# A Mamba scan with a fused feed-forward block: sums over the scan states by accumulating DMAs and GpSimd

### Which function is being tuned?

```python
xn = layernorm(x)                                  # x: 16 x 2048 x 2048 f32
xz = xn @ W_xproj.T                                # delta_r (128), B (16), C (16)
delta = softplus(delta_r @ W_dt.T + b_dt)
dA = exp(delta[..., None] * A)                     # A = -exp(A_log), N = 16 states
Bu = delta[..., None] * B * xn[..., None]
h_t = dA_t * h_(t-1) + Bu_t                        # scan along T = 2048
y_t = sum over the 16 states of h_t * C_t          # the sum that the change is about
out = x + (y + xn * D_param) + relu(xn @ sign(up).T * us) @ sign(down).T * ds * os
```

### Which lines change?

Three things. `add_last` is gone, and `add_two` now does all additions of a step, each of 1024 elements: for scans 4 to 11 by a DMA that POOL issues, from SBUF to SBUF with `accum_op` add, from the 17th step on (in the first tile by POOL's own instruction as before), and for scans 12 to 15 by POOL's instruction always. The products have three buffers of 1024 elements where there were two, and to make room there is one buffer for x where there were two and four for Bu where there were five. The transposes of a step, the addition of x and its store stand two positions later.

```diff
-LB = 5
+LB = 4
-        w_t = sb("w_t", [128, 4 * TT], F32)
+        w_t = sb("w_t", [128, 3 * 2 * TT], F32)
-        xz = sb("xz", [128, 2 * TT], F32)
+        xz = sb("xz", [128, TT], F32)
+        s_add = [sem(f"s_add{i}") for i in range(3)]
+        def places(g):
+            s, n = divmod(g, N)
+            o = (s % 2) * 2048 + (n - 1) % 4 * TT
+            i = n // 2 % 3
+            return acc[:, o:o + 2 * TT], w_t[:, i * 2 * TT:(i + 1) * 2 * TT], i
         def after_two(g):
...
-                need(DVE, tk["w_free", n // 2 % 2])
+                need(DVE, tk.get(("w_free", i)))
             need(DVE, tk["scan", g], tk["bct", k, 2 + n // 8])
             tk["w", g] = tk["w", g - 1] = done(DVE.tensor_tensor(
-                to[:, o:o + 2 * TT], ps_h[:, a * 512:(a + 2) * 512],
+                ac if n < 4 else w, ps_h[:, a * 512:(a + 2) * 512],
                 bct[:, (15 + n) * TT:(17 + n) * TT], ALU.mult), s_dve)
         def add_two(g):
...
-            need(POOL, tk["w", g], tk.get(("add", g - 4)))
-            tk["add", g] = tk["w_free", n // 2 % 2] = done(POOL.tensor_tensor(
-                ac, ac, w_t[:, o:o + 2 * TT], ALU.add), s_pool)
-        def add_last(g):
-            s, n = divmod(g, N)
-            ac = acc[:, (s % 2) * 2048:(s % 2 + 1) * 2048]
-            need(DVE, tk["w", g], tk["add", g - 4], tk["add", g - 6])
-            tk["acc", s] = done(DVE.tensor_tensor(ac, ac, w_t[:, :], ALU.add), s_dve)
+            ac, w, i = places(g)
+            need(POOL, tk["w", g], tk["w", g - 4] if n < 8 else tk["add", g - 4])
+            if n < 12 and s >= NDC:
+                t = done(POOL.dma_start(ac, w, accum_op=ALU.add), s_add[i], 16)
+            else:
+                t = done(POOL.tensor_tensor(ac, ac, w, ALU.add), s_pool)
+            tk["add", g] = tk["w_free", i] = tk["acc", s] = t
         def load_xz(s):
...
-            need(SP, past("zs", s - 2))
+            need(SP, past("zs", s - 1))
...
-            at(p + 10, lambda s=s: load_xz(s))
-            at(p + 18, lambda s=s: z_trans(s))
-            at(p + 20.5, lambda s=s: z_add(s))
-            at(p + 22, lambda s=s: z_store(s))
+            at(p + 12, lambda s=s: load_xz(s))
+            at(p + 20, lambda s=s: z_trans(s))
+            at(p + 22.5, lambda s=s: z_add(s))
+            at(p + 24, lambda s=s: z_store(s))
...
-                if 4 <= g % N < 12:
+                if g % N > 4:
                     at(g + 0.7, lambda g=g: add_two(g))
-            if g % N == N - 1:
-                at(g + 0.5, lambda g=g: add_last(g))
```

More of the change, by code:

```diff
@@ L131, in build_nc @@
         s_bct = [sem(f"s_bct{i}") for i in range(4)]
-        s_xz = [sem("s_xz0"), sem("s_xz1")]
-        s_zs = [sem("s_zs0"), sem("s_zs1")]
+        s_xz, s_zs = sem("s_xz"), sem("s_zs")
+        s_add = [sem(f"s_add{i}") for i in range(3)]
         s_zf = [sem("s_zf0"), sem("s_zf1")]
@@ L464, in after_two @@
             a = (g - 1) % LA
-            ac = acc[:, (s % 2) * 2048:(s % 2 + 1) * 2048]
-            to = ac if n < 4 else w_t
-            o = (n - 1) % 4 * TT
+            ac, w, i = places(g)
             if n < 4:
@@ L470, in after_two @@
             else:
-                need(DVE, tk["w_free", n // 2 % 2])
+                need(DVE, tk.get(("w_free", i)))
             need(DVE, tk["scan", g], tk["bct", k, 2 + n // 8])
             tk["w", g] = tk["w", g - 1] = done(DVE.tensor_tensor(
-                to[:, o:o + 2 * TT], ps_h[:, a * 512:(a + 2) * 512],
+                ac if n < 4 else w, ps_h[:, a * 512:(a + 2) * 512],
                 bct[:, (15 + n) * TT:(17 + n) * TT], ALU.mult), s_dve)
-            if n < 4:
-                tk["w_free", n // 2 % 2] = past("acc", s - 1)
         def add_two(g):
             s, n = divmod(g, N)
-            o = (n - 1) % 4 * TT
-            ac = acc[:, (s % 2) * 2048 + o:(s % 2) * 2048 + o + 2 * TT]
-            need(POOL, tk["w", g], tk.get(("add", g - 4)))
-            tk["add", g] = tk["w_free", n // 2 % 2] = done(POOL.tensor_tensor(
-                ac, ac, w_t[:, o:o + 2 * TT], ALU.add), s_pool)
-        def add_last(g):
-            s, n = divmod(g, N)
-            ac = acc[:, (s % 2) * 2048:(s % 2 + 1) * 2048]
-            need(DVE, tk["w", g], tk["add", g - 4], tk["add", g - 6])
-            tk["acc", s] = done(DVE.tensor_tensor(ac, ac, w_t[:, :], ALU.add), s_dve)
+            ac, w, i = places(g)
+            need(POOL, tk["w", g], tk["w", g - 4] if n < 8 else tk["add", g - 4])
[4 more added lines that the diff above has]
+            tk["add", g] = tk["w_free", i] = tk["acc", s] = t
         def load_xz(s):
             k, c = divmod(s, NDC)
-            need(SP, past("zs", s - 2))
+            need(SP, past("zs", s - 1))
             tk["xz", s] = dma(
-                xz[:, (s % 2) * TT:(s % 2 + 1) * TT].rearrange("p (b c) -> p b c", b=4),
+                xz[:, :].rearrange("p (b c) -> p b c", b=4),
                 x_d[k * TT:(k + 1) * TT, c * 128:(c + 1) * 128].rearrange(
-                    "(b p) c -> p b c", p=128), s_xz[s % 2])
+                    "(b p) c -> p b c", p=128), s_xz)
         def z_trans(s):
@@ L516, in z_add @@
             need(DVE, tk["zT", s], tk["xz", s])
-            sl = xz[:, (s % 2) * TT:(s % 2 + 1) * TT]
+            sl = xz[:, :]
             tk["z_add", s] = tk["z_free"] = done(
@@ L526, in z_store @@
                     "(b p) c -> p b c", p=128),
-                xz[:, (s % 2) * TT:(s % 2 + 1) * TT].rearrange("p (b c) -> p b c", b=4),
-                s_zs[s % 2])
+                xz[:, :].rearrange("p (b c) -> p b c", b=4), s_zs)
         def unit_pos(m):
@@ L679, in build_nc @@
                 f_pos = max(p + 4.5, f_pos + 3)
-                if (f_pos - 4.8) % 16 > 10.7:
-                    f_pos += 16 - (f_pos - 4.8) % 16
+                if (f_pos - 6.8) % 16 > 10.7:
+                    f_pos += 16 - (f_pos - 6.8) % 16
                 at(f_pos, lambda s=s: f_trans(s))
@@ L701, in build_nc @@
                 fn()
-        for s in s_os:
+        for s in s_os + s_add:
             SP.wait_ge(s.h, s.n)
```

### Where does the old version spend its time?

The page is one execution under the profiler, slowest core; times in us unless marked ns, Lnnn a source line. Parts: engine busy times, 40 slices in busy tenths (PEclk is TensorE's granted clock), DMA queues, the critical chain, the costliest instruction groups (busy, mean ns, idle before and its releaser), DMA issues.

```text
span 4596.2 us, 72422 instructions; the slowest of 8 cores (4568.7 to 4596.2 us)
## 1 busy us (share of the span) xinstructions
PE 4152.3 (90%) x21120; PEld 2061.6 (45%) x21120; DVE 4159.7 (91%) x3456; ACT 2635.6 (57%) x4718; POOL 3899.7 (85%) x2716
## 2 busy tenths in 40 slices
PE   2777777789999999999999999999999999999999
PEld 1333333344544445444544455444554445544444
DVE  0788888889999999999999999999999999999997
ACT  4788766756545664455545665465544665445432
POOL 0678877789898898998989999989899998998986
PEclk8889888899999999999999999999999999999999
DMA  5888889843455334543454434543355434543343
GB/s 173 242 247 251 250 261 277 257 133 111 135 159 146 101 110 145 157 131 101 122 177 133 113 107 141 169 130 106 110 160 155 118 104 121 161 123 84 92 114 109
DMA packets 557576, 693.45 MB, mean 151 GB/s; under 512 B 102400, under 2 KB 364800, under 8 KB 552832
## 3 DMA queue, kind: packets, MB, share of 16 engines
q1 hardware_dynamic: 557184, 688.82, 51.9%
HBM read 570.98 MB, written 117.70 MB: 150 GB/s over the span
## 4 chain that ended last, share of the span: by engine, by line
DVE 29%; PE 20%; issue 19%; POOL 12%; DMA 9%; ACT 8%; DVEq 1%; SPq 1%; ACTq 0%; POOLq 0%
DVE ps_h L444 24%; PE ps_f L584 17%; DMA ld<-w 7%; POOL acc L485 6%; POOL Bu L429 5%; DVE w_t L473 3%; ACT ps_h L421 2%; PE ps_z L510 2%; ACT wr L541 1%; DVE acc L473 1%; DMA ld<-x 1%; POOL u L406 1%; ACT xnt L292 1%; PE ps_m L336 1%; ACT hid L594 1%
## 5 line engine op out<-in xcount | busy, mean ns | idle before, releaser
L429 POOL TENSOR_TENSOR Bu<-u,bct 128x512 f32<-128x512 f32 x2048 | 2573.4, 1275 | 520.7 <-DVE ps_h L444 490.2
L584 PE MATMUL ps_f<-xn,wr 128*128 128x512 bf16 x8192 | 1861.6, 386 | 186.2 <-ACT wr L541 65.5
L584 PE MATMUL ps_f<-hid,wr 128*128 128x512 bf16 x8192 | 1863.3, 387 | 129.5 <-ACT st L455 81.2
L444 DVE TENSOR_TENSOR_SCAN ps_h<-ps_h,st,Bu 128x512 f32<-128x512 f32 x1536 | 1900.5, 1275 | 26.1 <-ACT ps_h L421 26.0
L421 ACT ACTIVATE ps_h<-delta,negA 128x512 f32<-128x512 f32 x2048 | 1331.4, 682 | 601.1 <-DVE w_t L473 312.5
L584 PEld LDWEIGHTS ps_f<-xn,wr 128*128 128x128 fp8e4 x8192 | 795.3, 99 | 1203.9 <-issue 329.4
L584 PEld LDWEIGHTS ps_f<-hid,wr 128*128 128x128 fp8e4 x8192 | 808.3, 99 | 1103.9 <-issue 219.1
L485 POOL TENSOR_TENSOR acc<-acc,w_t 128x1024 f32<-128x1024 f32 x512 | 1205.1, 2354 | 26.5 <-DVE w_t L473 26.4
L473 DVE TENSOR_TENSOR w_t<-ps_h,bct 128x1024 f32<-128x1024 f32 x768 | 940.2, 1224 | 118.4 <-POOL acc L485 49.2
L444 DVE TENSOR_TENSOR_SCAN ps_h<-ps_h,Bu 128x512 f32<-128x512 f32 x512 | 602.7, 1215 | 179.1 <-ACT ps_h L421 178.9
L455 ACT COPY st<-ps_h 128x2 f32<-128x2 f32 x768 | 119.8, 156 | 1013.6 <-DVE w_t L473 558.9
(11 more groups left out here) (41 smaller groups left out, 1158.1 us busy)
## 6 DMA issues: line engine op xcount, KB each, us to landing
wr<-scr_w SPq DMA_DIRECT2D x896, 256.0 KB, 2.8
ld<-w SPq DMA_DIRECT2D x256, 512.0 KB, 6.1
ld<-x SPq DMA_DIRECT2D x128, 512.0 KB, 4.5
bct<-scr_bc SPq DMA_DIRECT2D x32, 1024.0 KB, 7.0
scr_w<-wr SPq DMA_DIRECT2D x128, 256.0 KB, 6.7
xz<-x SPq DMA_DIRECT2D x128, 256.0 KB, 3.8
scr_z<-xz SPq DMA_DIRECT2D x128, 256.0 KB, 4.8
zf<-scr_z SPq DMA_DIRECT2D x128, 256.0 KB, 3.9
```

What stands on the lines that cost most here:

```text
L429: tk["Bu", g] = done(POOL.tensor_tensor(Bu[:, b * TT:(b + 1) * TT], u_t[:, :], bct[:, n * TT:(n + 1) * TT], ALU.mult), s_pool)
L444: tk["scan", g] = done(DVE.tensor_tensor_scan(h, h, Bu[:, b * TT:(b + 1) * TT], first, ALU.mult, ALU.add), s_dve)
L584: ins = PE.matmul(ps_f[:, b * 512:(b + 1) * 512], W[:, i * 128:(i + 1) * 128], rhs, start=(i == 0 and (up or q == 0)), stop=(i == 15 and ( ...
```

### How long did it take before?

| | before |
|---|---|
| time, median of 3 runs | 4593.83 us (4590.36 to 4747.52) |
| the profiled execution: its time, and its span | 4597.26 us, 4596.2 us |
| PE busy | 4152.3 us (90%) |
| DVE busy | 4159.7 us (91%) |
| POOL busy | 3899.7 us (85%) |
| ACT busy | 2635.6 us (57%) |
| DMA engines' share taken by packets of the one queue for data | 51.9% |

### What did the forecast say?

VectorE and TensorE were taken to share the limit; 92 us won behind the first 1200 us and some 15 us within them, together 107 us, gave about 4487 us, 8 times in 10 between 4425 and 4640.

### Faster or slower?

Change in run time: -2.3%.

| | before | after |
|---|---|---|
| time, median of 4 runs | 4592.09 us (4589.63 to 4747.52) | 4485.47 us (4480.63 to 4725.47) |
| ratio, 95% interval | | 0.9766 [0.9744, 0.9788] |
| the profiled execution: its time, and its span | 4597.26 us, 4596.2 us | 4480.77 us, 4479.7 us |
| PE busy | 90% | 92% |
| DVE busy | 91% | 85% |

The kernel is 2.3% faster.

The account below looks back on a forecast made before the run.

Parts of the forecast that it names:

- VectorE and TensorE share the limit, and only TensorE's idle 84 us of the 2400 from 2000 to 4400 us can be won: From 2000 to 4400 us, VectorE busy 2303.7 us, TensorE 2316.4; the change was to win 65 of TensorE's idle 84 us.
- Removing it wins 92 us behind the first 1200 us: Over the 3400 us behind the first 1200, a 2.7% gain from removing most of TensorE's idle time: 92 us.
- Some 15 us more come from the first 1200 us: In the kernel's first 1200 us, a further gain of some 15 us.
- Four issues of at most 1.2 us keep GpSimd near 90% and off the limit: From 2000 to 4400 us, GpSimd sheds 334 us of additions and gains four DMA issues a step, costing 341 us.
- The DMA share goes to 0.65 to 0.85, a landing takes 6 to 9 us and just fits: Each step's four 512 KB DMAs add 2 MB; a landing precedes the addition to the same sum, 8.4 us later.
- The way to a slower kernel, a landing of 12 us or more that stalls GpSimd: GpSimd waits 4 us twice a step, 2 us staying over 112 steps: about 4820 us; 0.16 for slower by over 2%.
- One buffer for x and four for Bu cost little: Over the kernel's steps, having fewer x and Bu buffers was to cost little; no size given.

### Why was the prediction right in its mechanism, and where two terms of its sum missed?

The main cause: VectorE's own work, 32.5 us of every 33.8 us step, set the pace before, and its last addition was 2.76 us of it in each of 128 steps; the change takes the addition off VectorE, and TensorE becomes the limit. With 2.45 us of other work a step put back on VectorE, and all else as changed, the kernel took 4584.8 us, ratio to before 0.9996 [0.9984, 1.0008]; the changed kernel takes 4485.5 us, before 4592.1 us.

The prediction gave 4487 us; that it came within 2 us is luck, as two terms of its sum were off by 37 and 28 us in opposite directions. Point by point:

- *VectorE and TensorE share the limit, and only TensorE's idle 84 us of the 2400 from 2000 to 4400 us can be won.* Right in the main. Idle time fell to 21 us, and leaving out a sixteenth of the feed-forward matmuls took 109 us off the changed kernel but nothing off the kernel before (4586.1 us). So VectorE was the limit before, TensorE close behind, and TensorE is the limit after. The additions took 349 us of VectorE over the run; what of it did not come off the time is idle time of VectorE now.
- *Removing it wins 92 us behind the first 1200 us.* Right for the idle time, too small as a whole. TensorE had 16870 instructions left at 1200 us before, done in 3396 us, and 16933 in 3280 us after: 201.3 and 193.7 ns each, a gain of about 129 us. Its idle time there fell by 92 us, from 128 to 35, as forecast. The other 36 us are busy time, 193.7 ns an instruction before and 191.6 after, which I had taken as fixed work. Some 13 us of these are the clock, by my estimate: the lower level (1.2 GHz) was granted for 38.5 us before and 8.2 us after, and 104 matmuls took 36.8 us in it before, 16 took 7.0 us after, where one takes 0.19 us at the higher level. In the one such stretch looked at closely the lower level came behind 2.29 us in which TensorE had no work. What the other 23 us are stays open; short stalls inside what counts as busy would look like this.
- *Some 15 us more come from the first 1200 us.* Wrong sign. At 1200 us the changed kernel was 63 TensorE instructions behind (4187 against 4250), about 13 us. The step that failed is that I gave the adding DMAs no price where the DMA engines were already full: from 600 to 1200 us their share rose from 0.68 to 0.85, and the time that ScalarE waited for weights from 83.4 to 108.4 us. With all additions as GpSimd instructions and no adding DMA the share was 0.68 and that wait 85.3 us, and at 1200 us the kernel was 49 instructions ahead of the kernel before; with the additions of scans 4 to 11 left out it was 15 ahead. 129 less 13 us make the 116 us between the two profiled spans (107 us between the medians), so the two errors nearly cancelled against the forecast of 107 us.
- *Four issues of at most 1.2 us keep GpSimd near 90% and off the limit.* An issue took 0.88 us, and GpSimd is busy 85% from 2000 to 4400 us.
- *The DMA share goes to 0.65 to 0.85, a landing takes 6 to 9 us and just fits.* It is 0.75 to 0.80, the median landing 6.3 us, against 7.5 us between the issues of two additions to the same sum (3006.82 and 3014.28 us in the trace); GpSimd waited 14.7 us of 2400 for landings. An adding DMA costs the DMA engines more than plain traffic: 28.1% of the engines' time for 235 MB, against 50.5% for 689 MB, 1.6 times as much per byte, and packets of the same 4096 bytes took 349 and 220 ns. The Trainium skill, "Collectives: The Full Stack", section "The bandwidth ceiling: the fold count and why AG ≠ RS ≠ AR", says of ReduceScatter that its adding transfers are slower than a copy because the add needs two source reads. The two queues agree in direction, though the other one moves data to and from HBM, so that they are no clean comparison.
- *The way to a slower kernel, a landing of 12 us or more that stalls GpSimd.* It did not come. Its price of 2 us a step was also too low by the prediction's own numbers: two waits of 4 us, less the 3.3 us a step that GpSimd stood idle before, leave nearly 5 us. Where VectorE had to wait for a landing (its last addition kept, behind the DMAs) the kernel did become slower than before, 4673.8 us.
- *One buffer for x and four for Bu cost little.* Not measured by themselves, but VectorE waited only 0.3 us of 2400 for a Bu.

What the sum did not see is that the adding DMAs are the smaller part of the change. With the six additions all on GpSimd the kernel took 4510.6 us, so about 75 of the 106 us need no DMA; the DMAs add some 30 us net, and with them left out altogether (additions missing) it took 4434.5 us, so they still cost 46 us. GpSimd could take two more additions of 2.35 us because VectorE's addition had stretched one Bu a step from 1.16 to 3.2 us.

### What carries over to other kernels?

When two engines are both 96% busy, their shares do not tell which is the limit. A test does: take a known amount of work off one, or put it on the other, before and after the change, and see which moves the time. Work moved to a second engine may cost less there than the busy sums say if the old instruction was also stretching that engine's work, so look at the longest duration of a group beside its median. Price a DMA that replaces an instruction also in the part of the kernel where the DMA engines are fullest: here about 40% of its cost fell in the 210 us in which it met the loading of weights. And when an engine's idle gaps go, look at its granted clock too, as its busy time may shrink with them.

### What did the runs show of the hardware?

An f32 addition on VectorE with both operands in SBUF and a GpSimd multiplication beside it slow each other: one Bu took 3207 ns where the median was 1158 ns (in the cases looked at some 2.2 us of its 3.2 us lie beside the addition), and VectorE's addition took 2763 ns in the mean beside GpSimd's work, but 2292 ns in the 64 of 70 cases in which GpSimd did nothing beside it (in the kernel that kept it behind the adding DMAs). VectorE's products and scans, which read one operand from PSUM, showed no such stretch: without the addition the longest of 18 Bu took 1182 ns. The Trainium skill, "SBUF — State Buffer", section "🔬 SBUF: two separate sides", says that a VectorE instruction with two SBUF inputs and a GpSimd one that reads SBUF hold a shared port pair in turn, each for its whole instruction. These durations agree with that.

A DMA of 512 KB that adds inside SBUF held GpSimd for 0.88 us and landed in 6.3 us with the engines 0.75 to 0.80 busy. Beside it, the reloads of weights took 3.7 us instead of 2.8 us. GpSimd's own instructions took longer too: a Bu 1199 ns in the mean against 1158 ns in the kernel with these additions left out, and the `u` multiplication 1465 ns against 1156 ns. The cause of that was not tested.
